# Lightning weights of a perceiver layer in 16 loads of 1 MB instead of 32 of 512 KB

## The edit

The lightning units 39 to 70 are loaded two at a time: 16 loads of 1 MB, with 8 KB in a row for each partition, into four pair rooms of 8 KB a partition. To that end the host lays out the weights and the context in pairs of units, a load of one unit reads 4 KB out of each row of 8 KB, and the ring is one tensor of 15 rooms that begins at 112 KB instead of 15 separate ones. A pair waits until both units that its room held last are used, and TensorE's wait for either unit is for the landing of the whole pair. The order of the loads is new as well. With G, U and D for the gate, up and down loads, it was and becomes:

The last four down loads wait for rooms of the ring: D12 to D15 for the use of units up to 70, 68, 67 and 69 before, and up to 68, 70, 66 and 64 after. The diff:

```diff
 ULQ, ULV, UWO = ULK + 8, ULK + 16, ULK + 24
 UNITS = ULK + 32
 
-LOADS = [5, 12, 2, 13, 0, 1, 3, 14, 10, 4, 8, 6, 7, 15, 23, 9, 16, 11, 20, 21, 22, 28, 17, 30, 31, 18, 19, 29, 24, 26, 34, 25, 37, 27, 39, 36, 40, 32, 38, 35, 42, 33, 43, 44, 49, 41, 45, 46, 47, 50, 48, 52, 51, 53, 54, 55, 57, 56, 61, 58, 65, 68, 60, 59, 70, 62, 69, 63, 64, 67, 66]
+LOADS = [(5,), (12,), (2,), (13,), (0,), (1,), (3,), (14,), (10,), (4,), (8,), (6,), (7,), (15,), (23,), (9,), (16,), (11,), (20,), (21,), (22,), (28,), (17,), (30,), (31,), (18,), (19,), (29,), (24,), (26,), (34,), (25,), (37,), (27,), (36,), (32,), (38,), (41, 42), (33,), (35,), (39, 40), (45, 46), (43, 44), (47, 48), (49, 50), (51, 52), (53, 54), (55, 56), (57, 58), (61, 62), (59, 60), (63, 64), (67, 68), (65, 66), (69, 70)]
 
 R, RL, RX = 11, 8, 4
 
 
 def slots_of(room):
-    return [(room - 128) // 4, (room - 128) // 4 + 1]
+    return [(room - 112) // 4, (room - 112) // 4 + 1]
 
 
 def ring_slots():
 
-    holds, turns = [None] * (R + RX), [0] * (R + RX)
-    slot, turn, last = {}, {}, {}
-    for k in LOADS:
-        own = [*range(R), *range(R, R + RX)] if k in UQ else range(R if k < ULK else RL)
-        s = min(own, key=lambda n: -1 if holds[n] is None else holds[n])
-        slot[k], last[k] = s, holds[s]
-        holds[s] = k
+
+
+    holds, turns = [None] * (RX + R), [0] * (RX + R)
+    slot, first, turn, last = {}, {}, {}, {}
+    for load in LOADS:
+        n = len(load)
+        low = 0 if load[0] in UQ else RX
+        high = RX + (R if load[0] < ULK else RL)
+        held = lambda s: max(-1 if holds[m] is None else holds[m] for m in range(s, s + n))
+        s = min([*range(RX, high - n + 1), *range(low, RX)], key=held)
         turns[s] += 1
-        turn[k] = turns[s]
-    return slot, turn, last
-
-
-SLOT, TURN, LAST = ring_slots()
+        last[load] = held(s)
+        for m, k in enumerate(load):
+            slot[k], first[k], turn[k] = s + m, s, turns[s]
+            holds[s + m] = k
+    return slot, first, turn, last
+
+
+SLOT, FIRST, TURN, LAST = ring_slots()
+ARRIVAL = [k for load in LOADS for k in load]
 
 
 def units_before(room):
 
-    return max(k for k in LOADS if SLOT[k] in slots_of(room)) + 1
+    return max(k for k in ARRIVAL if SLOT[k] in slots_of(room)) + 1
 
 
 NG = 16
@@ -82,9 +89,9 @@
 UP_ROOMS = [8 * n for n in FREED] + [204, 212, 160, 168]
 DOWN_ROOMS = [UP_ROOMS[n] for n in FREED] + [128, 136, 144, 152]
 
-GATE_BEFORE = [14, 16, 19, 19, 20, 24, 24, 26, 26, 27, 28, 28, 28, 28, 28, 28]
-UP_BEFORE = [39, 40, 42, 42, 42, 42, 43, 43, 43, 43, 43, 43, 46, 46, 46, 47]
-DOWN_BEFORE = [67, 69, 71, 71, 71, 71, 71, 71, 71, 71, 71, 71, 71, 71, 71, 71]
+GATE_BEFORE = [0, 11, 14, 16, 16, 19, 21, 21, 23, 26, 27, 28, 28, 28, 28, 29]
+UP_BEFORE = [37, 37, 39, 39, 39, 39, 40, 40, 40, 40, 41, 41, 42, 43, 43, 43]
+DOWN_BEFORE = [51, 53, 55, 55, 55, 55, 55, 55, 55, 55, 55, 55, 55, 55, 55, 55]
 
 ACT_SUMS = {'scores0': 2, 'keys00': 3, 'keys03': 8, 'exp1': 9, 'keys11': 11, 'keys13': 13, 'scores2': 14, 'keys21': 15, 'keys23': 16, 'scores3': 19, 'exp3': 28, 'own': 32, 'output': 34, 'residual': 37, 'tokens': 38, 'gated0': 39, 'gated1': 40, 'squared1': 41, 'gated2': 42, 'gated3': 43, 'hidden': 44}
 ACT_ROUNDS = {'scores0': 1, 'keys03': 2, 'exp2': 4, 'keys20': 6, 'keys21': 7, 'keys22': 12, 'keys23': 17, 'exp3': 18, 'own': 23, 'lqT': 29, 'vtok': 31, 'gated0': 32, 'gated2': 37, 'squared3': 38}
@@ -104,14 +111,14 @@
 
     places = list(zip(GATE_BEFORE + UP_BEFORE + DOWN_BEFORE, range(NF)))
     order = []
-    for n in range(UNITS + 1):
+    for n in range(len(LOADS) + 1):
         order += [("f", f) for b, f in places if b == n]
-        order += [("a", k) for k in LOADS[n:n + 1]]
+        order += [("a", load) for load in LOADS[n:n + 1]]
     return order
 
 
 ORDER = dma_order()
-MASK_AFTER = LOADS.index(UC[3])
+MASK_AFTER = next(n for n, load in enumerate(LOADS) if UC[3] in load)
 
 
 WO_CHUNKS = [0, 1, 4, 5, 2, 3, 6, 7]
@@ -177,7 +184,8 @@
             tern[f] = at(f"tern{f}", f_room(f), [P, 2, 2048], BF16)[:, :, 0:1024]
 
 
-        ring = [at(f"ring{s}", 128 + 4 * s if s < R else 112 + 4 * (s - R), [P, 1024], F32) for s in range(R + RX)]
+        rings = at("ring", 112, [P, 1024 * (RX + R)], F32)
+        ring = [rings[:, 1024 * s:1024 * s + 1024] for s in range(RX + R)]
         bvb = at("bvb", 172, [P, E], F32)
         keysT = at("keysT", 204, [P, EB, 512], F32)
         x = at("x", 176, [P, E], F32)
@@ -263,7 +271,7 @@
         bvb_taken = sem("bvb_taken")
         mask_landed = sem("mask_landed")
         lnw_landed = sem("lnw_landed")
-        ring_landed = [sem(f"ring_landed{s}") for s in range(R + RX)]
+        ring_landed = [sem(f"ring_landed{s}") for s in range(RX + R)]
         ffn_landed = [sem(f"ffn_landed{s}") for s in range(NG)]
         tail_landed = sem("tail_landed")
         out_landed = sem("out_landed")
@@ -350,7 +358,7 @@
         y_done = sem("y_done")
 
         def wait_unit(eng, k):
-            eng.wait_ge(ring_landed[SLOT[k]], 16 * TURN[k])
+            eng.wait_ge(ring_landed[FIRST[k]], 16 * TURN[k])
 
         def wait_ffn(eng, f):
             eng.wait_ge(ffn_landed[f % NG], 16 * (f // NG + 1))
@@ -373,18 +381,24 @@
         def _(sp):
             sp.dma_start(x[:], x_in).then_inc(x_landed, 16)
 
-            def source(k):
-                for first, units in enumerate((UQ, UK, UV)):
-                    if k in units:
-                        return wx[EB * first + units.index(k)]
-                return ctx[UC.index(k)] if k < ULK else wl[k - ULK]
+            def source(load):
+
+                k = load[0]
+                if k >= ULK:
+                    units, n = wl, k - ULK
+                elif k in UC:
+                    units, n = ctx, UC.index(k)
+                else:
+                    units, n = wx, next(EB * first + own.index(k) for first, own in enumerate((UQ, UK, UV)) if k in own)
+                return units[n // 2][:, 1024 * (n % 2):1024 * (n % 2 + len(load))]
 
             for kind, n in ORDER:
                 if kind == "a":
-                    if LAST[n] is not None:
+                    if LAST[n] >= 0:
 
                         sp.wait_ge(unit_used, LAST[n] + 1)
-                    sp.dma_start(ring[SLOT[n]][:], source(n)).then_inc(ring_landed[SLOT[n]], 16)
+                    s = FIRST[n[0]]
+                    sp.dma_start(rings[:, 1024 * s:1024 * (s + len(n))], source(n)).then_inc(ring_landed[s], 16)
                 else:
                     m, u = divmod(n, NG)
                     if m == 0 and 8 * u >= 112:
@@ -1289,14 +1303,17 @@
     def rows(w_io):
         return w_io.reshape(EB, P, E)
 
+    def paired(units):
+        return units.reshape(-1, 2, P, E).transpose(0, 2, 1, 3).reshape(-1, P, 2 * E)
+
     def hidden_units(w):
         return w.reshape(2, IC, 512, EB // 2, 2, P).transpose(1, 3, 5, 4, 0, 2).reshape(NG, P, 2048)
 
     down = a["L0_ffn_w_down"].T.reshape(NG, 2, P, E).transpose(0, 2, 1, 3).reshape(NG, P, 2048)
     shared = {
-        "wx": np.concatenate([rows(a[f"L0_xattn_W{n}"].T) for n in "qkv"]),
+        "wx": paired(np.concatenate([rows(a[f"L0_xattn_W{n}"].T) for n in "qkv"])),
         "bv": a["L0_xattn_bv"],
-        "wl": np.concatenate([*(rows(a[f"L0_attn_W{n}"]) for n in "kqv"), rows(a["L0_attn_Wo"])[WO_CHUNKS]]),
+        "wl": paired(np.concatenate([*(rows(a[f"L0_attn_W{n}"]) for n in "kqv"), rows(a["L0_attn_Wo"])[WO_CHUNKS]])),
         "wf": np.concatenate([hidden_units(a["L0_ffn_w_gate"]), hidden_units(a["L0_ffn_w_up"]), down]),
         "lnw_in": np.stack([a["L0_ffn_ln_weight"].reshape(2 * IC, 512), _spread()], axis=1),
     }
@@ -1312,7 +1329,7 @@
         one = {
             "x_in": a["x"][b][order],
             "mask": np.concatenate([mask[:, :KO], mask[:, KO:][:, order]], axis=1).reshape(P, 2, 1024).transpose(1, 0, 2),
-            "ctx": old.reshape(VT, P, E),
+            "ctx": paired(np.concatenate([old, np.zeros((P, E), old.dtype)]).reshape(VT + 1, P, E)),
             "tables_in": np.concatenate([rot, *columns, dist], axis=1),
         }
         one = {k: np.ascontiguousarray(v, dtype=np.float32) for k, v in one.items()}
```

## What the kernel has to compute

```python
# B = 4, 128 tokens, E = 1024, 16 heads of 64, context of 2048 rows, hidden size 4096
x = x + xattn(layernorm(x))      # cross attention: softmax(Q K^T / sqrt(E) + mask) V, one head;
                                 # the last 128 rows of the context are replaced by K_new, V_new
x = x + attn(layernorm(x))       # "lightning" attention: q, k, v = x @ Wq, x @ Wk, x @ Wv (1024 x 1024 each)
                                 # rotary, decayed linear attention per head, rms norm, @ Wo (1024 x 1024)
x = x + ffn(layernorm(x))        # down(rms(silu(gate(x)) * up(x))), the weights rounded to -1, 0, 1
                                 # by weight_quant: scale = 1 / mean(|w|) over the whole matrix
```

## Baseline

| | |
|---|---|
| device time, slowest core, median of 3 runs | 306.52 us (305.27 to 308.02) |
| profiled execution, span of the slowest core | 302.0 us (297.1 to 302.0 over the cores) |
| TensorE busy / VectorE / ScalarE / GpSimd | 234.3 / 171.3 / 148.1 / 9.3 us |
| moved by DMA | 89.75 MB, mean 297 GB/s |
| share of the DMA engines' time, main queue | 87.5% |
| the 32 lightning loads, issue to landing | 10.7 us each (median) |
| the 46 paired feed-forward loads, issue to landing | 16.8 us each (median) |
| mean granted TensorE clock, dies 0 and 1 | 0.857 and 0.875 |

### Its profile

How to read it: one execution, slowest core, us unless ns; L and a number is a source line. 1 busy time by engine, 2 the same in 40 slices (tenths; PEclk the granted TensorE clock), 3 DMA queues, 4 the chain that set the end, 5 groups by cost and what they waited for, 6 DMA issues and landing times.

```text
span 302.0 us, 2358 instructions; the slowest of 8 cores (297.1 to 302.0 us)
## 1 busy us (share of the span) xinstructions
PE 234.3 (78%) x844; PEld 111.3 (37%) x844; DVE 171.3 (57%) x189; ACT 148.1 (49%) x162; POOL 9.3 (3%) x17
## 2 busy tenths in 40 slices
PE   0599999999889948979848876588997789720274
PEld 0454534554355314534323432233652234320121
DVE  2220202121222188699984896879635485858994
ACT  1100361348348506590067402362968178875991
POOL 0100000000000000000000100000003310000000
PEclk9998878898899879998879879999899969975559
DMA  6999995999999998999999999999999999995001
GB/s 187 309 327 350 337 344 193 372 243 326 332 356 343 341 339 329 282 331 333 348 339 329 338 352 340 339 334 313 323 314 303 334 333 350 343 347 201 0 0 35
DMA packets 18045, 89.75 MB, mean 297 GB/s; under 512 B 2025, under 2 KB 2153, under 8 KB 12018
## 3 DMA queue, kind: packets, MB, share of 16 engines
q1 hardware_dynamic: 17648, 88.74, 87.5%
q10 hardware_dynamic: 386, 0.87, 1.0%
HBM read 89.34 MB, written 0.26 MB: 297 GB/s over the span
## 4 chain that ended last, share of the span: by engine, by line
DMA 26%; PE 13%; DVE 8%; SPq 2%; issue 1%; DVEq 0%
DMA ring<-wl 19%; DMA ffn_raw<-wf 8%; PE ps L946 5%; DVE w_pair L668 3%; DVE tern_pair L673 3%; PE ps L1251 3%; PE ps L1188 2%; PE ps L955 1%; PE ps L1145 1%; SPq L409 1%; PE ps L966 0%; SPq L387 0%; PE ps L962 0%; DVE xd L851 0%; DVE xd L923 0%
## 5 line engine op out<-in xcount | busy, mean ns | idle before, releaser
L946 PE MATMUL ps<-ring,xT 128*128 128x512 f32 x152 | 81.9, 693 | 16.1 <-DMA ring<-wl 8.8
L464 ACT ACTIVATE junk<-ffn_pair 128x2048 fp8e4<-128x2048 f32 x32 | 61.1, 1910 | 30.0 <-DMA ffn_pair<-wf 29.2
L946 PEld LDWEIGHTS ps<-ring,xT 128*128 128x128 f32 x152 | 32.1, 219 | 59.5 <-issue 42.6
L484 ACT ACTIVATE w_pair<-ffn_pair,scalars 128x4096 int16<-128x4096 f32 x13 | 47.6, 3703 | 11.6 <-DVE scalars L653 11.6
L673 DVE TENSOR_SCALAR tern_pair<-w_pair 128x4096 fp8e4<-128x4096 int16 (+1 forms) x23 | 44.8, 1966 | 1.4
L630 DVE TENSOR_REDUCE scalars<-ffn_pair 128x1 f32<-128x2048 f32 x14 | 31.4, 2280 | 11.9 <-DMA ffn_pair<-wf 11.9
L991 PE MATMUL ps<-keysT,qT 128*128 128x512 f32 x64 | 32.7, 670 | 0.1
L501 ACT COPY keysT<-ps 128x512 f32<-128x512 f32 x15 | 8.7, 582 | 39.7 <-PE ps L966 39.7
L716 DVE COPY keysT<-ps 128x512 f32<-128x512 f32 x15 | 10.4, 690 | 30.5 <-PE ps L966 30.5
L966 PE MATMUL ps<-ident,ring 128*128 128x128 f32 x120 | 18.2, 302 | 11.7 <-DMA ring<-ctx 11.3
L1009 PE MATMUL ps<-ring,pT 128*128 128x512 f32 x48 | 23.5, 614 | 0.5 <-DVE pT L754 0.4
(11 more groups left out here) (161 smaller groups left out, 189.0 us busy)
## 6 DMA issues: line engine op xcount, KB each, us to landing
ffn_pair<-wf SPq DMA_DIRECT2D x46, 1024.0 KB, 16.8
ring<-wl SPq DMA_DIRECT2D x32, 512.0 KB, 10.7
ring<-wx SPq DMA_DIRECT2D x24, 512.0 KB, 15.5
ring<-ctx SPq DMA_DIRECT2D x15, 512.0 KB, 9.8
ffn_raw<-wf SPq DMA_DIRECT2D x1, 1024.0 KB, 22.0
ffn_raw<-wf SPq DMA_DIRECT2D x2, 512.0 KB, 22.9
x<-x_in SPq DMA_DIRECT2D x1, 512.0 KB, 5.5
sc<-mask SPq DMA_DIRECT2D x1, 512.0 KB, 11.0
```

What stands on the lines that cost most here:

```text
L464: nc.scalar.activation(junk[:], raw[f], ACT.Abs, accum_out=absacc[:, f:f + 1], saturate=False).then_inc(abs_act, 1)
L484: nc.scalar.activation(w16_of(r), raw_of(r), ACT.Copy, scale=wscale[:, m:m + 1]).then_inc(round_act, 1)
L946: ins = nc.tensor.matmul(ps[:, b + h, :], lhs[:, c, :], ring[SLOT[units[c]]][:, 512 * h:512 * h + 512], start=(c == 0), stop=(stop and c = ...
```

## Measured

Run time went up by 5.4%.

The kernel after takes 324.25 us (median of 4 runs, 322.62 to 326.46), the kernel before 306.70 us in the same comparison (305.27 to 308.02). The ratio is 1.054, with a 95% interval of 1.050 to 1.059: slower by 5.4%, where 1.3% faster was forecast. The profiled execution took 323.52 us, with a span of 321.4 us on its slowest core, core 6, against 302.0 us before: 19.4 us more.

What follows compares the result with a forecast made beforehand. The prediction took the stream of loads, its rate and holes, to bound the kernel: 306.5 - 2.5 (8 KB rows) - 2.0 (hole) + 0.5 (later TensorE start), about 302.5 us, range 297.5 to 307.5 us.

Steps and rivals of the forecast that it cites:

- The strongest slower ending: Late TensorE start and coarse pair rooms stall the queue at 60-135 or 195-225 us, rate gains nothing: about 309.5 us.
- The term for rows of 8 KB: Lightning loads, 16.8 MB: 8 KB rows raise 323 to 346 GB/s, a gain of 3.5 us, taken as 2.5 us.
- The term for the hole: 45 to 60 us: G2, G3, G4 ahead of unit 16 cover 3.75 us lost; gain 2 us, G0's delay costs 0.5.
- missing as cover later: Gate loads moved forward into the 45 to 60 us hole no longer cover later waits; gain therefore taken as 2 us.
- The end is set by the stream of loads: Whole kernel: last feed-forward load lands at 277.0 us; the remaining 25 us of the 302.0 us span stay unchanged.

## Looking back

### Why the prediction was wrong

The forecast was 302.5 us, 1.3% faster; the kernel took 324.25 us, 5.4% slower.

**The main cause.** To load the lightning weights two units at a time, the host code also laid out the cross attention weights and the context in pairs, so that each of their 39 single-unit loads now reads 128 pieces of 4 KB at a distance of 8 KB, where it read 512 KB in one piece. That alone, put into the kernel before with everything else left as it was, made it 323.9 us, 5.1% slower (3.8 to 6.3%), as much as the whole loss. Taken out of the kernel after, with its pair rooms and its new order kept, it left 308.4 us, where the kernel before took 308.3 us on the same chip. The bytes and the size of those packets did not change; the DMA engines were shown as busy as before (mean share over the eight cores 0.986 before and 0.995 after, between 15 and 90 us), but moved 296 GB/s there instead of 331. In the mean over the cores the packets of the main queue took 278.8 us instead of 264.9, 13.9 of the 18.0 us by which the spans grew; the rest is time in which the queue stood idle, above all between 120 and 135 us (share 0.66 instead of 0.99).

**The step that failed: the loads of the other units were taken as unchanged.** The forecast counted what the lightning loads gain by longer rows and what the new order gains, and never priced the new source of the cross attention and context loads, although the diff shows it: the slice that reads half of a row. With equal bytes and equal packets they were taken to keep their 338 GB/s. The strongest slower ending that the forecast named, a queue held back by late rooms at 309.5 us, was also another mechanism: new order and pair rooms without the half-row reads took 308.4 us.

**What the distance does.** In the kernel before, with nothing but the distance between the pieces changed (the profiled execution of each; rates and packet times are means over the eight cores, with the lowest and highest core):

| pieces of 4 KB | time, us | GB/s between 15 and 90 us | packets of the main queue, us |
|---|---|---|---|
| in one piece | 306.7 to 308.3 (medians beside the others) | 331 (318 to 337) | 264.9 |
| at 8 KB | 323.9 | 294 (278 to 317) | 279.1 |
| at 12 KB | 308.0 | 326 (315 to 336) | 266.7 |
| at 16 KB | 322.2 | 294 (273 to 314) | 276.5 |
| at 24 KB | 311.8 to 318.4 (the profile is of the longest run) | 316 (300 to 335) | 270.3 |

Pieces at 12 KB cost nothing that could be measured (ratio 1.002, 0.997 to 1.006), pieces at 8 KB and at 16 KB cost the same 5%, and pieces at 24 KB lay between, with too few runs for a size. So the loss comes from where the pieces lie and not from the gaps as such. The Trainium skill, page "DMA: Bandwidth & Descriptors", section "Latency and other measured facts", tells of copies between HBM tensors, in tiles with rows of 16 KB, that came at 207 GB/s at a row pitch of 512 KB, at 164 GB/s at 2 MB, at 103 GB/s at 4 MB, and at 214 GB/s again with 4 KB added to the pitch of 4 MB; it offers channel aliasing as an unverified inference. The runs here agree in that 4 KB more of pitch restored the rate (294 GB/s at 8 KB, 326 at 12 KB). They differ in where a loss begins: by the page's figures 512 KB is almost free, while here 8 KB and 16 KB took 11% of the rate. Which part of the memory or of the path to it is uneven was not shown, nor whether a core that loads alone would lose anything: 16 KB cost no more than 8 KB, against the idea that each doubling halves the places that serve a load, and the 24 KB runs fit neither "all even places alike" nor "powers of two alone".

**The term for rows of 8 KB (2.5 us of gain) was mis-sized: no gain of that size shows.** It compared 326 and 320 GB/s in the stretches of lightning loads with 346 GB/s in the feed-forward part and put most of the difference to the size of the rows. With only the order changed, single lightning loads with rows of 4 KB came at 314, 344 and 339 GB/s between 195 and 240 us on the slowest core; over the eight cores they came at 331 GB/s, and the paired ones, in the kernel after with the other units in one piece, at 334. So the slower stretches of the kernel before were not slow by their row size; a gain of 1% in rate, half a microsecond over the 16.8 MB, would be within the spread. The forecast had seen its counterexample, 338 GB/s with rows of 4 KB between 15 and 30 us, and gave it too little weight. The times don't contradict this, but they are coarse: 308.4 us with pairs and new order (four runs, 303.9 to 310.0) beside 308.3 us for the kernel before, 308.2 us with the new order alone beside 307.8 us. They do not exclude 2.5 us by themselves.

**The term for the hole (2 us of gain, 0.5 us of cost) was mis-sized: the net was nothing.** The order alone took 308.23 us, 1.002 (0.999 to 1.006) of the kernel before. More gate loads ahead do cover part of the wait between 45 and 60 us, where the share went from 0.75 to 0.86, but they are missing later: between 120 and 135 us it was 0.70, where it had been 0.95. In these two stretches (0.14 + 0.30) x 15 = 6.6 us were without transfer, against (0.25 + 0.05) x 15 = 4.5 us before. These are the slowest cores of single executions and only show where the holes lie. It reads as if a fixed sum of loads that can go ahead was moved, not enlarged. The forecast named this ("missing as cover later") and still kept 2 of the 3.75 us as gain. Besides, the hole of 3.75 us was read from the slowest core alone: core 2 of the same execution had a share of 1.01 in that stretch, and the mean over the eight cores was 0.95, a hole of 0.75 us.

```profile
45.00:60.00 15.00, 15.00 (x49) 8.02 (x48) 3.47 (x6) 3.88 (x6) 0.00 (x0) 0.83 1.01 332
```

**What held.** The end is set by the stream of loads: the last one landed 19.3 us later, the span grew by 19.4 us, and what comes behind the last load stayed at 25 us. A gate load ahead of all units delays TensorE's start on the context by 3 to 4 us (a longest wait of 12.7 us in the kernel after with its units in one piece and of 13.7 us with the order alone, instead of 9.5). What this costs by itself was not measured; the order as a whole, with it, cost nothing that shows. The pair rooms, coarser by one unit, cost nothing that could be resolved either.

### What to carry to other kernels

When data is laid out anew for one group of loads, look at how every other load reads it: the same bytes in packets of the same size can come a tenth slower, and the busy share of the DMA engines does not tell, only GB/s beside it does. The safest way is to leave the other loads their own layout: here only the lightning weights needed pairs, and the same kernel with the rest in one piece took 308.4 us instead of 324.25. Where a slice of wider rows has to be loaded, try another pitch; here 4 KB pieces at 12 KB were free and at 8 and 16 KB cost 5% of the kernel. And before a hole or a rate is priced, look at all cores: the hole of 3.75 us was 0.75 us in the mean over them. A rate difference between two stretches is not the effect of the one property in which they are known to differ, least of all where a third stretch speaks against it.

### What the runs showed of the hardware that was not expected

- Reads of 4 KB pieces among other loads, between 15 and 90 us, means over the eight cores at a DMA share of 0.98 to 0.99: 331 GB/s in one piece, 326 at 12 KB, 316 at 24 KB, 294 at 8 KB, 294 at 16 KB. Between 15 and 30 us 24 KB was as slow as 8 and 16 KB (302, 304 and 309 GB/s, against 336 in one piece and 336 at 12 KB); between 60 and 75 us it had 316 GB/s and they had 266 and 270.
- Rows of 8 KB were hardly faster than rows of 4 KB that lie one behind the other: 334 GB/s in loads of 1 MB against 331 GB/s in loads of 512 KB, issued in the same order, between 195 and 240 us.
- A slower stream fills one hole and opens another: with pieces at 8 KB in the kernel before, the share of core 0 between 45 and 60 us was 0.99 instead of 0.75, at 253 instead of 282 GB/s, and between 120 and 135 us the mean share over the eight cores was 0.80 instead of 0.99.
